# A fused attention and expert kernel: another way to centre the weights, a new order of work, two chains for the last tile

## What was changed

- The warm-up products are five instead of three, and one more stands between the key weights' means and the keys. They multiply `cen_n`, a matrix of -1/256 which VectorE now sets.
- The weights are centred by adding one product of `cen_n` with the weights (two terms) to the weights, on VectorE, for keys and queries alike; the query weights arrive transposed. The matrix `cen_d`, the four products of the key weights, and ScalarE's centring and the four transposes of the query weights are gone.
- The biases are loaded already spread over 128 partitions (256 KB and 136 KB) instead of being spread by two products with one row.
- Queries of all four pairs stay in PSUM; the key sums lie in PSUM beside the products, and the value bias is added after the other terms.
- Both halves of the mix are copied by ScalarE. The splits of the expert weights, the residual adds and the query maps stand in other places; VectorE makes six low parts instead of five.
- The last tile's sum is made in two chains, its turned weights and its bias product go to banks of their own, and the bias product stands right behind the third expert product.

```diff
-WARM_UP = 3
+WARM_UP = 5
+BRIDGE = 1
...
-DVE_PIECES = (0, 1, 2, 3, 4)
+DVE_PIECES = (0, 1, 2, 3, 4, 5)
 
 
 def need(engine, semaphore, count):
...
-            sp.dma_start(wk_t[:, :, :], wk).then_inc(ld_w[0], 16)
+            def load_projection(n, m):
+                sp.dma_start(wkq_t[:, n], m).then_inc(ld_w[n], 16)
+
+            load_projection(0, wk)
             load_image(0)
             load_tokens(0)
+            sp.dma_start(b_raw[:, :], b_kq).then_inc(ld_bkq, 16)
             load_image(1)
             load_tokens(1)
+            sp.dma_start(b_og[:, :], b_gate).then_inc(ld_bog, 16)
             load_image(2)
             load_tokens(2)
             load_image(3)
-            sp.dma_start(wq_rows[:, :, :], wq).then_inc(ld_w[1], 16)
+            load_projection(1, wq)
             load_tokens(3)
             load_experts(0)
             sp.dma_start(wo_raw[:, :, :], wo).then_inc(ld_wo, 16)
@@ -255,7 +258,7 @@
             for t in range(TILES - 1):
                 sp.wait_ge(y_set, t + 1)
                 sp.dma_start(out[t], y[:, t]).then_inc(y_stored, 16)
-            sp.wait_ge(last_step, 5)
+            sp.wait_ge(last_step, 10)
             sp.dma_start(out[TILES - 1], y[:, TILES - 1]).then_inc(y_stored, 16)
             sp.wait_ge(y_stored, 16 * TILES)
 
@@ -265,10 +268,6 @@
             gp.wait_ge(const_set, 1)
             gp.affine_select(out=ident[:, :], in_=ident[:, :], compare_op=ALU.not_equal, fill=1.0, base=0,
                              pattern=[[-1, P]], channel_multiplier=1).then_inc(const_set, 1)
...
-                if s == 0:
-                    add_bias(3)
+                if s in (1, 3):
+                    add_bias((s + 3) // 2)
                 if s < TILES - 1:
                     add_pair(s)
 
             scale_input(0)
             scale_input(1)
             scale_input(2)
+            add_bias(0)
             scale_input(3)
             add_up_keys(1)
-            add_bias(0)
             add_up_keys(2)
             add_up_keys(3)
             fold_keys()
-            add_bias(1)
-            add_bias(2)
+            gp.wait_ge(qz_dve, 1)
+            experts_low(6)
+            experts_low(7)
             dot_queries(1)
-            experts_low(5)
-            experts_low(6)
             scale_queries(1)
             scale_tokens(0)
-            experts_low(7)
             scale_tokens(1)
+            add_bias(1)
             dot_queries(2)
...
+            def biases_in(n):
+                act.wait_ge(ld_bkq, 16)
+                at = slice(n * C, (n + 1) * C)
+                act.activation(b_kq1[:, at], b_raw[:, at], ACT.Identity, bias=1.0).then_inc(bias_set, 1)
...
             def mix_out():
-                act.wait_ge(mix_done, 1)
-                act.activation(mix[:, 0], mix_banks[0][:, 0:CM], ACT.Copy).then_inc(mix_act, 1)
+                for d in range(K2):
+                    act.wait_ge(mix_done, d + 1)
+                    act.activation(mix[:, d], mix_banks[d][:, 0:CM], ACT.Copy).then_inc(mix_set, 1)
...
+            biases_in(0)
             keys_exp(0)
             normalise(0)
+            biases_in(1)
+            normalise(1)
             keys_exp(1)
-            normalise(1)
-            centre_query_weights()
+            normalise(2)
             keys_exp(2)
-            normalise(2)
+            experts_high(0)
+            normalise(3)
             keys_exp(3)
-            query_weights_in()
-            normalise(3)
-            experts_high(0)
             experts_high(1)
+            experts_high(2)
             output_bias()
+            experts_high(3)
             queries_exp(0)
             output_weights()
-            experts_high(2)
+            products_out()
             key_sums_out()
-            products_out()
-            experts_high(3)
             experts_high(4)
+            experts_high(5)
+            experts_high(6)
             queries_exp(1)
-            experts_high(5)
+            queries_out(0)
             mix_out()
-            queries_out(0)
-            experts_high(6)
+            experts_high(7)
             queries_exp(2)
-            experts_high(7)
+            biases_high()
             token_power(0)
             tokens_high(0)
-            biases_high()
             token_power(1)
             queries_exp(3)
             for s in range(TILES):
...
         def _(dve):
-            def key_weights_in():
-                dve.wait_ge(wk_centred, 2)
-                dve.tensor_copy(kq_w[0][:, 1], turn_banks[1][:, 0:C]).then_inc(w_in_dve, 1)
+            def weights_in(n):
+                dve.wait_ge(w_mean_done, n + 1)
+                for k in range(K2):
+                    dve.tensor_tensor(kq_w[n][:, k], turn_banks[n][:, 0:C], wkq_t[:, n, k], ALU.add).then_inc(w_set_in, 1)
 
...
             def queries_in(p):
+                if p == 0:
+                    dve.wait_ge(bias_set, 2)
                 dve.wait_ge(q_projected, 2 * p + 2)
                 for i in range(2):
                     t, at = 2 * p + i, slice(i * C, (i + 1) * C)
-                    dve.scalar_tensor_tensor(q_banks[p][:, at] if p < 2 else q_t[:, t], q_banks[p][:, at], rstd1[:, t:t + 1],
+                    dve.scalar_tensor_tensor(q_banks[p][:, at], q_banks[p][:, at], rstd1[:, t:t + 1],
                                              b_kq1[:, C:2 * C], ALU.mult, ALU.add).then_inc(q_t_set, 1)
 
             def queries_map(p):
...
-            def mix_out():
-                dve.wait_ge(mix_done, 2)
-                dve.tensor_copy(mix[:, 1], mix_banks[1][:, 0:CM]).then_inc(mix_dve, 1)
 
...
             def last_step_of_all():
                 t, i = TILES - 1, (TILES - 1) % 2
+                even, odd = acc_last[:, 0], acc_last[:, 1]
                 gate_choice(t)
-                add(t, 0, x2[:, t % 4])
-                add(t, 1)
-                add(t, 2)
-                dve.wait_ge(acc_step, ACCS * t + 3)
-                for n, e in enumerate((3, 4, 5, 6)):
-                    dve.wait_ge(experts_done, 4 * t + (e - 1) // 2 + 1)
-                    need(dve, last_step, n)
-                    dve.scalar_tensor_tensor(acc[:, i], expert_columns(t, e), w_scale[:, i, e:e + 1], acc[:, i],
-                                             ALU.mult, ALU.add).then_inc(last_step, 1)
+
+                def add_last(e, chain, base):
+                    if e > 1:
+                        dve.wait_ge(last_step, e - 1)
+                    if e:
+                        dve.wait_ge(experts_done, 4 * t + (e - 1) // 2 + 1)
+                    dve.scalar_tensor_tensor(chain, expert_columns(t, e) if e else p_g[:, GC:GC + C], w_scale[:, i, e:e + 1],
+                                             base, ALU.mult, ALU.add).then_inc(last_step, 1)
+
+                dve.wait_ge(w_scale_set, t + 1)
+                add_last(0, even, x2[:, t % 4])
+                dve.wait_ge(experts_done, 4 * t + 1)
+                dve.tensor_scalar(odd, expert_columns(t, 1), w_scale[:, i, 1:2], None, ALU.mult).then_inc(last_step, 1)
+                add_last(2, even, even)
+                add_last(3, odd, odd)
+                add_last(4, even, even)
+                add_last(5, odd, odd)
+                add_last(6, even, even)
+                dve.wait_ge(last_step, 6)
                 dve.wait_ge(be_done, TILES)
-                dve.wait_ge(last_step, 4)
-                dve.tensor_tensor(acc[:, i], p_be[:, 0:C], acc[:, i], ALU.add).then_inc(acc_step, 1)
+                dve.tensor_tensor(odd, p_o[:, 0:C], odd, ALU.add).then_inc(last_step, 1)
+                dve.wait_ge(last_step, 8)
+                dve.tensor_tensor(even, even, odd, ALU.add).then_inc(last_step, 1)
+                dve.wait_ge(last_step, 9)
                 dve.wait_ge(experts_done, 4 * t + 4)
-                dve.wait_ge(acc_step, ACCS * t + 4)
-                dve.scalar_tensor_tensor(y[:, t], expert_columns(t, 7), w_scale[:, i, 7:8], acc[:, i],
+                dve.scalar_tensor_tensor(y[:, t], expert_columns(t, 7), w_scale[:, i, 7:8], even,
                                          ALU.mult, ALU.add).then_inc(last_step, 1)
 
+            dve.memset(cen_n[:, :], -1.0 / C).then_inc(ones_set, 1)
             dve.memset(ones[:, :], 1.0).then_inc(ones_set, 1)
-            key_weights_in()
+            weights_in(0)
             input_stats(0)
+            keys_out(0)
             input_stats(1)
-            keys_out(0)
+            keys_map(0)
             input_stats(2)
-            keys_map(0)
             keys_out(1)
+            keys_out(2)
             input_stats(3)
             keys_map(1)
-            keys_out(2)
+            weights_in(1)
+            keys_map(2)
             keys_out(3)
-            keys_map(2)
             keys_map(3)
+            queries_in(0)
             experts_low(0)
+            queries_map(0)
             experts_low(1)
-            queries_in(0)
+            experts_low(2)
+            experts_low(3)
             input_means()
-            queries_map(0)
```

(187 more changed lines are left out.)

35 lines of the change are left out of this document (9 added, 26 removed).

## The computation

```python
v = ln_channels(x)                                    # over the 256 channels, eps 1e-6
Q = elu(wq @ v + bq) + 1;  K = elu(wk @ v + bk) + 1   # by heads
V = (wv @ v + bv) / L
KV = einsum('bhld,bhlv->bhdv', K, V)
Z = 1 / (einsum('bhld,bhd->bhl', Q, K.sum(tokens)) + 1e-6)
x = x + (wo @ (einsum('bhld,bhdv,bhl->bhlv', Q, KV, Z) * L) + bo)
t = tokens(x);  n = ln(t)                             # eps 1e-5
g = softmax(n @ W_gate + b_gate)                      # 8 experts
adapted = g - sigmoid(n @ W_thr + b_thr) * 0.25
w = adapted * (adapted >= 0);  w = w / sum(w)         # divisor 1 where the sum is 0
t = t + sum_e w[e] * (n @ W_exp[e] + b_exp[e])
```

## Baseline

| | |
|---|---|
| times of three runs | 103.58, 111.04, 113.7 us |
| profiled execution's own time | 103.83 us |
| its span, first to last instruction, slowest core | 101.4 us (cores 98.7 to 101.4) |
| mean granted TensorE clock, by core | 0.992 to 1.000 |
| TensorE products busy | 93.6 us (92%), 456 instructions |
| VectorE busy | 68.4 us (67%) |
| ScalarE busy | 46.0 us (45%) |
| GpSimd busy | 60.5 us (60%) |
| loads | 5.36 MB read, mean 64 GB/s over the span |

### Its profile

How to read it: one execution, slowest core, us unless ns; L and a number is a source line. 1 busy time by engine, 2 the same in 40 slices (tenths; PEclk the granted TensorE clock), 3 DMA queues, 4 the chain that set the end, 5 groups by cost and what they waited for, 6 DMA issues and landing times.

```text
span 101.4 us, 1660 instructions; the slowest of 8 cores (98.7 to 101.4 us)
## 1 busy us (share of the span) xinstructions
PE 93.6 (92%) x456; PEld 76.5 (75%) x456; DVE 68.4 (67%) x221; ACT 46.0 (45%) x137; POOL 60.5 (60%) x119
## 2 busy tenths in 40 slices
PE   5898999999999849999989999999999999999960
PEld 5364788886888638988958988988888889779840
DVE  0001739934929899969988767986864856856871
ACT  5031007999297384646055516433444454163110
POOL 6300465699940079999559972688716819628340
PEclk9999999999999999999999999999999999999999
DMA  2899989940000000000000010100100100101011
GB/s 19 278 201 273 326 229 273 327 186 6 0 3 0 3 0 0 0 0 3 0 6 0 0 52 0 52 0 3 52 0 6 52 0 12 40 0 52 0 58 52
DMA packets 4090, 6.50 MB, mean 64 GB/s; under 512 B 401, under 2 KB 1521, under 8 KB 4082
## 3 DMA queue, kind: packets, MB, share of 16 engines
q1 hardware_dynamic: 4080, 6.40, 21.6%
q10 hardware_dynamic: 2, 0.00, 0.0%
HBM read 5.36 MB, written 1.05 MB: 63 GB/s over the span
## 4 chain that ended last, share of the span: by engine, by line
PE 54%; DVE 24%; ACT 11%; issue 6%; DMA 2%; DVEq 0%
PE bank L843 47%; DVE acc L747 4%; ACT n L468 3%; DVE we_lo L609 2%; DMA b_one<-in_b_row 2%; PE bank L854 2%; DVE acc L785 2%; ACT k_e L475 2%; DVE bank L632 2%; DVE bank L644 2%; DVE q_t L644 2%; PE bank L953 2%; ACT q_e L479 1%; DVE den L664 1%; ACT we_hi L463 1%
## 5 line engine op out<-in xcount | busy, mean ns | idle before, releaser
L843 PE MATMUL bank<-we_hi,n_hi 128*128 128x512 f32 (+2 forms) x80 | 22.4, 361 | 0.3 <-DVE acc L747 0.3
L843 PE MATMUL bank<-we_hi,n_lo 128*128 128x512 f32 (+2 forms) x80 | 21.6, 351 | 0.0
L843 PE MATMUL bank<-we_lo,n_hi 128*128 128x512 f32 (+2 forms) x80 | 21.5, 350 | 0.0
L747 DVE SCALAR_TENSOR_TENSOR acc<-bank,w_scale,acc 128x256 f32<-128x256 f32 x30 | 14.5, 482 | 3.2 <-PE bank L843 2.2
L843 PEld LDWEIGHTS bank<-we_hi,n_lo 128*128 128x128 f32 x80 | 14.0, 189 | 2.1
L843 PEld LDWEIGHTS bank<-we_lo,n_hi 128*128 128x128 f32 x80 | 14.0, 188 | 2.1
L843 PEld LDWEIGHTS bank<-we_hi,n_hi 128*128 128x128 f32 x80 | 12.9, 189 | 2.1 <-DVE acc L747 0.8
L365 POOL TENSOR_TENSOR triple<-bias_sum,b_term 128x256 f32<-128x256 f32 x7 | 5.1, 729 | 10.7 <-ACT b_term L540 10.7
L843 PE MATMUL bank<-mix,q_turn 128*128 128x258 f32 x32 | 8.3, 382 | 1.4 <-DVE mix L686 1.4
L503 ACT ACTIVATE square<-x 128x256 f32<-128x256 f32 x8 | 3.3, 418 | 13.5 <-DVE x L696 13.5
L508 ACT ACTIVATE n_hi<-bank 128x256 fp32r<-128x256 f32 x8 | 3.1, 384 | 14.1 <-PE bank L953 14.1
(11 more groups left out here) (128 smaller groups left out, 197.6 us busy)
## 6 DMA issues: line engine op xcount, KB each, us to landing
we_raw<-in_w_gated SPq DMA_DIRECT2D x3, 512.0 KB, 12.4
x_in<-in_x_cm SPq DMA_DIRECT2D x4, 256.0 KB, 7.5
x_tok<-in_x_tm SPq DMA_DIRECT2D x4, 256.0 KB, 7.7
out_x<-y SPq DMA_DIRECT2D x8, 128.0 KB, 1.7
we_raw<-in_w_gated SPq DMA_DIRECT2D x1, 522.0 KB, 11.1
wk_t<-in_wk SPq DMA_DIRECT2D x1, 256.0 KB, 3.8
wq_rows<-in_wq SPq DMA_DIRECT2D x1, 256.0 KB, 8.3
wo_raw<-in_wo SPq DMA_DIRECT2D x1, 256.0 KB, 11.2
```

What stands on the lines that cost most here:

```text
L747: dve.scalar_tensor_tensor(acc[:, i], psum, w_scale[:, i, e:e + 1], acc[:, i] if base is None else base, ALU.mult, ALU.add).then_inc(acc_s ...
L843: m = pe.matmul(to, a, b, start=first and n == 0, stop=last and n == len(terms) - 1)
```

## A guess before measuring

TensorE was taken to bound nearly the whole span; 2.8 (head) + 0.8 (mix) - 0.7 (order) + 0.4 (tail) = 3.3 us off 103.7 us, plus some 0.4 us for small waits, gave 100.0 us, 98.2 to 102.2 in 8 of 10 cases.

## Measured

New time over old: 0.967, so faster.

The changed kernel takes 100.12 us (median of four runs, 99.92 to 100.47), the kernel before 103.58 and 103.64 us. The ratio is 0.967, with a 95% interval from 0.962 to 0.971: 3.5 us faster.

The account below looks back on a forecast made before the run.

Parts of the forecast that it names:

- 0.8 by the mix: Middle: ScalarE copying both halves of the mix should close most of TensorE's 1.35 us wait, gaining 0.8 us.
- 0.4 by the tail: Last tile: dependent adds 0.59 us apart become about 0.45 in two chains, less one more add, gaining 0.4 us.
- 0.4 for small waits: Some 0.4 us more off the time for small waits, added after the head, middle and tail terms.
- 0.7 for the order: Middle: VectorE's extra split and last query map before the first gate, and a 0.35 us longer mean product, cost 0.7 us.
- The head, 2.8 us: Start: two products and two VectorE adds replace bias and centring products, so keys start at about 7.6 us, 2.8 us earlier.
- everything else moves along with the keys: After the head: same doubling of pace, earlier by as much; VectorE's token statistics, behind the key weights, move along.
- The late gate: Middle: VectorE gets one more split and the last query map ahead of the first gate, part of the 0.7 us cost.
- The forecast way to slower: Loads hold tokens back, VectorE becomes the bound, TensorE idles 3 us before the first experts: 106 us; slower by over 2%: 0.05.
- its first half: Loads: the spread biases, 0.4 MB more, hold the tokens back by 1.4 us.

## Afterwards

### Why the sum came out and its terms did not

The measured 3.5 us have one main cause: the keys start 3.0 us sooner, because the spread of the biases and two of the four centring products no longer stand ahead of them on TensorE. With that work and the three warm-up products put back into the changed kernel the keys started 3.5 us later, the last add came 3.7 us later, and the time went back to 1.005 of the kernel before. The second cause is the rest of the change, the new order of work in the middle with its banks, without which much of this does not arrive: the head's change alone (biases loaded spread, one mean product for each weight matrix and six warm-up products, in the old order) took 101.86 us, 1.8 us under the kernel before, and the rest brings the other 1.7 us. That it is the order, and not the banks, is not shown.

**The time.** Forecast were 100.0 us in a range of 98.2 to 102.2, measured 100.12. That these agree so closely is luck. Besides the earlier start the forecast counted 0.9 us of gains: 0.8 by the mix, 0.4 by the tail and 0.4 for small waits, which rests on no row, less 0.7 for the order. From the first key to the last add the mean of the cores is 87.78 us before and 88.00 after, so none of the 0.9 us came. Two things filled the gap: the keys started 3.0 us sooner instead of 2.8, and the latest last add moved 3.4 us (98.77 to 95.35) where the mean moved 2.8, because the slow cores gained more than the quick ones. No term of the forecast stood for that.

**The head, 2.8 us.** The forecast of the start of the keys held: from 10.38 to about 7.6 us, measured 7.47 on that core, and 3.0 us sooner in the mean of the cores. The step that failed is that everything else moves along with the keys. With the head's change alone the last add moved only 1.2 us in the mean for a start 3.3 us sooner. Of the missing 2.1 us, 1.5 were lost before the first key sum: 0.87 by the mean product of the query weights, which now stands there (0.44 us of transposes behind it are gone for it), and 0.7 by longer key records, since TensorE waited 0.93 us in the mean for image tiles, where the kernel before never does. The other 0.6 us were lost behind it: on core 3 TensorE's waits between the first key sum and the first step rose from 1.6 to 3.0 us. It came to the key sums 1.0 us before ScalarE had them out, and the masked product was 0.6 us late. ScalarE had lost its centring, but stood in its list at output weights and splits.

**The middle, 0.8 us won by the mix and 0.7 us lost by the order.** Both had the wrong size, and the second the wrong sign once the keys start early. With the second half of the mix back on VectorE the kernel took 100.11 us, and adding the mix's move to the head's change alone gave 101.71 us after 101.86: the 1.35 us wait was worth nothing measurable, as another wait stood right behind it. What the forecast booked as a cost, a split and a query map more ahead of the first gate, belongs to the part that carries the earlier start to the end: from the first key to the last add 88.00 us, where the head's change alone had 89.92. By itself it gains nothing: with the keys late again the same stretch took 88.21 us, after 87.78 in the kernel before. The late gate did show, as a wait of 0.5 us for a bank, and the GpSimd chain as 0.8 us for a low part; both are smaller than the waits that went.

**The tail, 0.4 us.** The term was sized from the spacing of dependent adds, 0.59 us, as if the chain of sums alone set the end. With one chain put back for the last tile the kernel took 100.36 us, within the intervals, and from the add behind the third expert product to the last one both forms need the same, 1.70 and 1.71 us: the two chains get ahead of TensorE, wait 0.75 us for that product, and then pay for one more add. Before the change this could be read on core 7: the third product ended at about 96.8 us, and the add that takes it, the third of the four below, began at 97.06, so shortening the chain ahead of that add could gain no more than 0.3 us.

```profile
96.15 0.63 PE L843 MATMUL bank<-we_hi,n_lo 128*128 128x512 f32 x2
```

```profile
95.88 2.25 DVE L785 SCALAR_TENSOR_TENSOR acc<-bank,w_scale,acc 128x256 f32<-128x256 f32 x4
```

**The warm-up products.** With three instead of six the kernel took 100.39 us, within the intervals. The forecast had given the six no term of their own.

**The forecast way to slower** did not come as a loss: TensorE stayed the bound, and no gap of 3 us opened ahead of the experts. But its first half, image tiles that come late, did show. The loads grew by 0.4 MB, and on four cores TensorE waited for image tiles, 1.9 us in all on core 3; these were cores that turned to the quick pace early, and the core with the latest last add had no such wait. Whether the larger loads or only the earlier start of the keys brings these waits is open, as no run takes the larger loads away alone.

What stays open: which of the moved splits, sums, residual adds and banks carries the 1.7 us between the head's change alone and the whole; only the mix and the last step were taken out one at a time.

### What to carry to other kernels

When the bound engine's work is moved forward, list where each of the others stands at the moments when it will ask for their results: an engine with half of its time free (ScalarE was busy for 45% of the span) can still be at the wrong place in its list. Look at the loads in the same way: when the products move forward, they can arrive ahead of their operands. Do not book a single wait as a gain before looking at what would end next; here the end of a wait of 1.35 us was worth nothing that could be measured. For a last tile, compare the last products' ends with the adds that take them before shortening the adds.

### What the runs showed of the hardware

The spread between cores before the change was not expected. The same 32 key records took 7.1 to 7.2 us on cores 1, 4 and 5 and 8.9 to 9.6 us on the others, because those ran them at the quick pace from the first, at about 10 us, and the rest began them at the slow pace; on core 7 the pace doubled at about 14 us, after 3.76 us for eight records, where eight at the quick pace take 1.99 us. The key records of cores 0 and 1 in the kernel before:

```profile
9.85 9.61 PE L843 MATMUL bank<-k_w,x_in 128*128 128x256 f32 x32 [0.56 <-issue]
```

```profile
10.18 7.23 PE L843 MATMUL bank<-k_w,x_in 128*128 128x256 f32 x32 [0.56 <-issue]
```

The granted clock reads 1.00 in both stretches, so it does not show this step. Windows of TensorE on cores 0 and 1 of the kernel before (us, busy and count, granted clock, share of the DMA engines, GB/s) have 5 against 8 records in the same two microseconds:

```profile
10.00:12.00 2.00, 2.00 (x5) 1.00 1.10 332
```

```profile
10.00:12.00 2.00, 1.82 (x8) 1.00 1.02 323
```

The Trainium skill, page "TensorE: Matmul & The Clock Gate", section "What's actually happening", says that the throttled state, 1.2 GHz, is the default and that activity releases it, to 2.4 GHz. The records agree as far as they show it: all cores begin slow and turn quick under steady products, at half the time for a record, and which core turns first differs.

After the change a quick core gains nothing by its pace, as it meets the loads. The timeline of core 3 after:

```profile
5.92 1.99 PE L837 MATMUL bank<-k_w,x_in 128*128 128x256 f32 x8 [0.63 <-DVE k_w L579]
9.61 1.99 PE L837 MATMUL bank<-k_w,x_in 128*128 128x256 f32 x8 [1.69 <-DMA x_in<-in_x_cm]
11.80 3.74 PE L837 MATMUL bank<-k_w,x_in 128*128 128x256 f32 x16 [0.20 <-DMA x_in<-in_x_cm]
```

So the first key sum starts within 0.8 us on all cores (16.18 to 16.95), where it was 3.1 us before (16.43 to 19.54), and the latest last add, which sets the time, came 3.4 us sooner where the mean came 2.8 us sooner.
